# The first quad's maxima taken one batch ahead, and half of x1 normalised on ScalarE

## What was changed

In FIRST, SECOND and LOOP the lists gain max.4, take.4, mt.4 and mt_out.4, the maxima of quad 0 of the next batch; SECOND, LOOP and SEVENTH lose those of quad 0. ln1 is split: VectorE normalises tiles 0 and 1, and makes -mean*rstd for ScalarE, which normalises tiles 2 and 3; each half has its own semaphore. All lists have a new order and new banks. In the first batch the projections wait for the high halves of the weights, and for the low halves only ahead of the products that use them. The start has 16 dummy matmuls for 9. The diff, with the other lists left out and LOOP shortened:

```diff
 BANKS = 8
-WARM_UP = 9
+WARM_UP = 16
...
 LOOP_ORDER = """
-    v_out.0 v.0@4 take.1.0 take.0.0 ln1 max.1.0@5 max.1.9@0 take.1.9 max.0.0@6 qk.3@3 take.1.6 take.0.8 x1_lo.0
-    part_write.2.1 load_res x1_lo.1 part_write.3.0 take.1.2 part_write.2.0 take.0.2 qk.2@4 take.0.1 max.0.8@2 v.1@7 v.2@5
-    swish.0 max.1.6@1 take.0.9 x1t.0@3 x1t.1@4 swiglu.0 max.1.2@0 v.3@1 v_out.1 v_out.2 max.0.2@2 swish.1 part_write.3.1
...
-    exp.1.0@1 exp.1.1@4 exp.1.2@7 take.3.5 pv.0.1 pv.0.2 pv.0.3 take.3.1 part_write.0.1 max.3.1@2 exp.1.9@1 exp.1.8@3
-    max.3.9@4 max.3.0@7 take.3.9 max.3.7@6 take.3.0 qk.0@0 take.3.7 max.3.3@4 take.3.3 exp.2.4@2 exp.2.2@5 take.3.6
-    max.3.6@1 exp.2.7@7 qk.1@6 mt.3@2 pv.1.0@4 exp.2.1@2 mt_out.3 part_write.1.1 exp.2.5@7 exp.2.0@3 exp.2.6@5 exp.2.9@6
-    pv.1.1 nt.0@1 pv.1.2 exp.2.3@3 ffn_stats.0 part_write.1.0 ffn_stats.1 pv.1.3 exp.2.8@2 exp.3.7@5 part_write.0.0
-    exp.3.8@3 exp.3.6@1 exp.3.1@2 exp.3.0@6 exp.3.3@4 nt_out.0 nt.1@0 pv.2.0@5 ln2 pv.2.1 nt_out.1 nt_out.2 exp.3.2@2
-    exp.3.9@7 stack_read.0 exp.3.4@0 exp.3.5@3 pv.2.2 at.0@4 pv.3.0@6 pv.2.3 pv.3.1 pv.3.2 pv.3.3 nt.2@2 nt.3@0 wo.0.0@6
-    at.1@3 wo.1.0@2 nt_out.3 wo.0.1 wo.1.1 res_bias store
+    part_write.3.1 take.1.0 qk.3@4 v_out.0 v_out.1 take.1.2 max.1.0@0 ln1 v.0@5 v.1@1 take.1.7 take.1.5 max.1.8@4 x1_lo.0
+    max.1.2@3 x1_lo.1 max.1.7@7 qk.2@6 max.1.1@0 max.1.5@1 part_write.2.0 take.1.1 take.1.8 x1t.0@2 take.1.4 x1t.1@3 v.2@5
+    v_out.2 max.1.3@7 exp.0.9@6 exp.0.1@2 swish.0 exp.0.5@1 max.1.4@5 take.1.3 swiglu.0 up.0@3 swish.1 xsq swish.2 up.1@6
+    gate.0@1 up.2@2 gate.1@5 hidden_hi.0 swiglu.1 up.3@3 part_write.3.0 max.1.6@6 load_next take.1.6 hidden_hi.1 max.1.9@2
+    swish.3 gate.2@1 take.1.9 gate.3@4 part_write.2.1 hidden_hi.2 swiglu.2 up.4@3 swiglu.3 max.2.7@1 exp.0.0@2 exp.0.4@0
+    take.2.7 max.2.4@5 max.3.7@6 take.3.7 stack_read.1 take.2.4 up.5@7 swish.4 gate.4@1 mt_out.1 mt.1@4 v_out.3 hidden_hi.3
+    swish.5 swiglu.4 take.2.2 v.3@6 up.6@3 swish.6 max.2.9@4 swiglu.5 max.2.2@2 take.2.9 exp.0.8@5 exp.0.7@0 gate.5@6
+    hidden_hi.4 take.3.2 raise ssum@5 max.2.6@1 exp.0.3@0 max.3.2@7 exp.0.6@3 take.2.6 gate.6@6 hidden_hi.5 swiglu.6 up.7@0
+    exp.0.2@2 take.3.6 max.3.3@7 max.2.1@3 swish.7 take.3.3 max.3.6@5 down.0.0@4 gate.7@6 exp.1.9@5 take.2.5 max.2.8@2
+    exp.1.2@1 max.2.5@0 take.2.8 swiglu.7 down.0.1 pv.0.0@7 take.2.1 pv.0.1 pv.0.2 scale hidden_hi.6 take.2.3 pv.0.3
...
+    down.1.0@1 hidden_hi.7 mt_out.2 take.3.0 exp.1.1@2 max.3.0@6 down.1.1 down.0.4 max.3.1@2 max.3.4@5 exp.1.3@0 exp.1.8@3
+    max.3.5@7 down.1.2 down.0.5 max.3.9@6 take.3.4 take.3.5 take.3.1 exp.1.0@5 exp.1.5@0 qk.1@3 down.1.3 take.3.9
+    part_write.1.0 mt.3@7 qk.0@6 mt_out.3 exp.2.7@2 exp.1.4@3 exp.2.9@0 exp.2.0@7 down.1.4 down.0.6 down.1.5 ffn_sum.0
+    ffn_stats.0 down.0.7 down.1.6 ffn_sum.1 exp.2.5@5 ffn_stats.1 down.1.7 part_write.0.0 exp.2.1@3 exp.2.6@4 exp.2.3@2
+    exp.2.2@0 exp.2.8@7 pv.1.0@6 pv.1.1 pv.1.2 pv.1.3 ln2 exp.2.4@5 exp.3.1@3 exp.3.9@0 exp.3.7@1 exp.3.8@4 nt_out.0 nt.0@7
+    part_write.1.1 exp.3.6@2 pv.2.0@5 pv.2.1 nt_out.1 pv.2.2 take.4.7 take.4.0 nt_out.2 take.4.8 pv.2.3 exp.3.3@7 nt.1@3
+    exp.3.0@1 take.4.2 exp.3.5@5 exp.3.2@6 exp.3.4@0 max.4.0@4 take.4.3 max.4.7@2 max.4.8@7 take.4.4 nt_out.3 nt.2@1
+    max.4.3@3 max.4.2@5 pv.3.0@2 pv.3.1 take.4.1 pv.3.2 pv.3.3 max.4.4@0 max.4.1@6 at.0@1 take.4.6 nt.3@5 max.4.9@4
+    max.4.6@2 take.4.5 max.4.5@3 wo.0.0@0 take.4.9 at.1@7 wo.1.0@5 part_write.0.1 stack_read.0 wo.0.1 res_bias mt_out.4
+    wo.1.1 mt.4@2 store
 """
...
@@ -348,6 +348,7 @@
         stats = sb("stats", [P, TT, 6], F32)
         mean_var = sb("mean_var", [P, TT, 2], F32)
         var_eps = sb("var_eps", [P, TT], F32)
+        shift = sb("shift", [P, 2], F32)
         rstd = sb("rstd", [P, TT], F32)
         x1 = sb("x1", [P, TT, HID], F32)
         x1_hi = sb("x1_hi", [P, FT, SEQ], F16)
@@ -407,7 +408,8 @@
         moments_done = sem("moments_done")
         var_done = sem("var_done")
         rstd_done = sem("rstd_done")
-        x1_done = sem("x1_done")
+        x1_done = [sem(f"x1_done{u}") for u in range(2)]
+        shift_done = sem("shift_done")
         x1_hi_done = sem("x1_hi_done")
         tanh_done = sem("tanh_done")
         hidden_hi_done = sem("hidden_hi_done")
@@ -649,9 +651,11 @@
                         if t < 2 and leads(name, step, "qk"):
                             rg.wait_all_drained(pe, [("tx", f) for f in range(FT)], step)
                             if first:
-                                pe.wait_ge(w_lo_done, 1)
+                                pe.wait_ge(w_hi_done, 1)
                         col = HID * (t % 2) + P * (t // 2)
                         for w, xs in ((w_hi, x_hi), (w_hi, x_lo), (w_lo, x_hi)):
+                            if first and w is w_lo and t < 2 and leads(name, step, "qk"):
+                                pe.wait_ge(w_lo_done, 1)
                             for f in range(FT):
                                 mm = pe.matmul(bank[:, :], w[:, f, col:col + P], xs[:, f, :], start=(f == 0 and w is w_hi and xs is x_hi),
                                                stop=(f == FT - 1 and w is w_lo))
@@ -659,8 +663,10 @@
                     elif kind == "v":
                         t = step[1]
                         if first and leads(name, step, "v"):
-                            pe.wait_ge(w_lo_done, 2)
+                            pe.wait_ge(w_hi_done, 2)
                         for xs, w in ((x_hi, w_hi), (x_lo, w_hi), (x_hi, w_lo)):
+                            if first and w is w_lo and leads(name, step, "v"):
+                                pe.wait_ge(w_lo_done, 2)
                             for f in range(FT):
                                 mm = pe.matmul(bank[:, 0:HID], xs[:, f, P * t:P * (t + 1)], w[:, f, 2 * HID:3 * HID],
                                                start=(f == 0 and w is w_hi and xs is x_hi), stop=(f == FT - 1 and w is w_lo))
@@ -731,7 +737,7 @@
                             rg.filled(mm, ("wo", u, 0))
                     elif kind == "x1t":
                         u = step[1]
-                        at_least(pe, x1_done, TT, b, 2 * u + 2)
+                        at_least(pe, x1_done[u], 2, b, 2)
                         for f in range(FT):
                             for i in range(2):
                                 mm = pe.transpose(bank[:, HID * f + P * i:HID * f + P * (i + 1)],
@@ -843,6 +849,11 @@
                     elif kind == "at":
                         rg.wait_filled(act, step)
                         rg.drained(act.activation(attn_t[:, step[1], :], rg.bank(step)[:, :], ACT.Copy), step)
+                    elif kind == "ln1" and name != "LAST":
+                        at_least(act, shift_done, 1, b, 1)
+                        for t in (2, 3):
+                            act.activation(x1[:, t, :], z[:, t, :], ACT.Identity, bias=shift[:, t - 2:t - 1],
+                                           scale=rstd[:, t:t + 1]).then_inc(x1_done[1], 1)
                     elif kind == "x1t":
                         u = step[1]
                         rg.wait_filled(act, step)
@@ -1011,9 +1022,13 @@
                     elif kind == "ln1":
                         if name == "LAST":
                             u = step[1]
-                            normalise(b, 0, x1, x1_done, range(2 * u, 2 * u + 2), u + 1)
+                            normalise(b, 0, x1, x1_done[u], range(2 * u, 2 * u + 2), u + 1)
                         else:
-                            normalise(b, 0, x1, x1_done)
+                            at_least(dve, rstd_done, 2, b, 1)
+                            dve.sem_inc(dve_passed, 1)
+                            dve.scalar_tensor_tensor(out=shift[:, :], in0=mean_var[:, 2:4, 0], scalar=-1.0, in1=rstd[:, 2:4],
+                                                     op0=ALU.mult, op1=ALU.mult).then_inc(shift_done, 1)
+                            normalise(b, 0, x1, x1_done[0], range(2))
                     elif kind == "x1_lo":
                         u = step[1]
                         x1t = ("x1t", u)
@@ -1045,6 +1060,8 @@
                         u = step[1]
                         sums = ("down", u, 0)
                         rg.wait_filled(dve, sums)
+                        at_least(dve, x1_done[u], 2, b, 2)
+                        dve.sem_inc(dve_passed, 1)
                         rg.drained(dve.scalar_tensor_tensor(
                             out=z[:, 2 * u:2 * u + 2, :].rearrange("p t d -> p (t d)"), in0=rg.bank(sums)[:, :], scalar=ffn_scale[:, 0:1],
                             in1=x1[:, 2 * u:2 * u + 2, :].rearrange("p t d -> p (t d)"), op0=ALU.mult, op1=ALU.add), sums)
@@ -1108,7 +1125,8 @@
                     kind, b = step[0], it + iteration_offset(step)
                     first = isinstance(b, int) and b == 0
                     if kind == "res_bias":
-                        at_least(pool, x1_done, TT, b, 0)
```

(38 more changed lines are left out.)

57 lines of the change are left out of this document (29 added, 28 removed).

## What the kernel has to compute

```python
    qkv = x @ Wqkv + bqkv
    scores = jnp.einsum('bhid,bhjd->bhij', q, k) * scale
    scores = scores + alibi_causal_bias(s, NUM_HEADS)
    attn = jax.nn.softmax(scores, axis=-1)
    out = jnp.einsum('bhij,bhjd->bhid', attn, v)
    return out @ Wo + bo
...
    up = jnp.einsum('bsd,ed->bse', x, wu)
    gate = jnp.einsum('bsd,ed->bse', x, wg)
    hidden = jax.nn.silu(up) * gate
    return jnp.einsum('bse,de->bsd', hidden, wd)
...
    x = _layernorm(x + _L0_attn_ref(x, L0_attn_Wqkv, L0_attn_bqkv, L0_attn_Wo, L0_attn_bo), axis=-1)
    x = _layernorm(x + _L0_ffn_ref(x, L0_ffn_W_up, L0_ffn_W_gate, L0_ffn_W_down), axis=-1)
```

## Where the time went without the edit

| | |
|---|---|
| time, median of 3 | 623.12 us (622.21 to 624.27) |
| the profiled execution's own time | 622.82 us |
| its span | 621.1 us |
| busy: TensorE (PE) | 565.9 us, 91% |
| busy: VectorE (DVE) | 478.6 us, 77% |
| busy: ScalarE (ACT) | 394.1 us, 63% |
| busy: GpSimd (POOL) | 310.1 us, 50% |

### Profiler output for the unedited kernel

How to read it: one execution, slowest core, us unless ns; L and a number is a source line. 1 busy time by engine, 2 the same in 40 slices (tenths; PEclk the granted TensorE clock), 3 DMA queues, 4 the chain that set the end, 5 groups by cost and what they waited for, 6 DMA issues and landing times.

```text
span 621.1 us, 12958 instructions
## 1 busy us (share of the span) xinstructions
PE 565.9 (91%) x4110; PEld 291.2 (47%) x4110; DVE 478.6 (77%) x1630; ACT 394.1 (63%) x677; POOL 310.1 (50%) x532
## 2 busy tenths in 40 slices
PE   4747979999999999999999999999999998999995
...
DVE  4179757997499947997499947997499947895666
ACT  4353874479555993479555993479555993279462
...
PEclk8675999999999999999989999999999999799998
...
GB/s 112 153 301 27 70 71 26 146 2 39 102 159 16 2 135 35 142 3 50 90 161 13 3 128 42 140 3 50 90 167 8 2 138 50 88 3 3 35 1 35
DMA packets 36433, 44.13 MB, mean 71 GB/s; under 512 B 5509, under 2 KB 32510, under 8 KB 36362
## 3 DMA queue, kind: packets, MB, share of 16 engines
...
## 4 chain that ended last, share of the span: by engine, by line
PE 55%; DVE 19%; ACT 15%; issue 8%; DMA 2%; POOL 1%; SPq 0%; DVEq 0%; POOLq 0%; ACTq 0%
PE bank L751 14%; ACT probs L838 9%; PE bank L763 8%; PE bank L704 8%; DVE bank L971 6%; PE bank L677 6%; PE bank L693 5%; PE bank L728 3%; PE bank L656 3%; DVE x L891 2%; ACT qk_parts L819 2%; DVE neg_max L971 2%; DVE z L1006 2%; ACT qk_rest L821 2%; DMA xin<-x_dram 1%
## 5 line engine op out<-in xcount | busy, mean ns | idle before, releaser
L971 DVE CUSTOM_DVE_ANT_0 bank<-bank,causal_wide 128x256 f32<-128x256 f32 (+3 forms) x512 | 234.9, 520 | 10.7 <-PE bank L677 10.3
L838 ACT ACTIVATE probs<-bank,exp_scale 128x512 f32<-128x512 f32 x320 | 195.6, 727 | 17.9 <-PE bank L693 17.4
L1102 POOL TENSOR_SCALAR_AFFINE_SELECT probs<-probs 128x256 f32<-128x256 f32 (+1 forms) x320 | 121.2, 386 | 63.6 <-ACT probs L838 59.9
L1152 POOL TENSOR_TENSOR hidden_lo<-hidden,hidden_hi 128x512 f16<-128x512 f32 (+1 forms) x72 | 75.4, 1051 | 110.7 <-ACT hidden_hi L869 110.2
L677 PE MATMUL bank<-k_stack,q_stack 62*128 62x256 f16 (+3 forms) x512 | 94.8, 311 | 6.1 <-DVE neg_max L971 5.5
L857 ACT ACTIVATE gating<-bank,tanh_scale 128x512 f32<-128x512 f32 (+1 forms) x72 | 45.7, 638 | 72.4 <-PE bank L751 72.3
L693 PE MATMUL bank<-q_stack,k_stack 64*128 64x256 f16 (+3 forms) x512 | 83.3, 305 | 7.9 <-DVE neg_max L971 3.3
L704 PE MATMUL bank<-probs,v_ones 128*32 128x512 f32 (+3 forms) x1024 | 84.9, 440 | 3.5 <-POOL probs L1102 3.5
L971 DVE DVE_READ_ACCUMULATOR2_ANT neg_max<- 128x1 f32 x512 | 71.0, 139 | 0.0
L763 PE MATMUL bank<-tern_down,hidden_hi 128*128 128x256 f16 x256 | 62.3, 275 | 0.4 <-POOL hidden_lo L1152 0.3
L763 PE MATMUL bank<-tern_down,hidden_lo 128*128 128x256 f16 x256 | 61.6, 273 | 0.0
...
## 6 DMA issues: line engine op xcount, KB each, us to landing
...
q_stack<-max_parts SPq DMA_DIRECT2D x128, 2.0 KB
```

The lines of the kernel that those rows point to most:

```text
L838: rg.drained(act.activation(probs[:, g % 2, n, :], rg.bank(step)[:, :], ACT.Exp, scale=exp_scale[:, 0:1]), step)
L971: taken = dve.tensor_tensor_reduce(scores, scores, causal_wide[:, SEQ - width:SEQ], -1.0, LOWEST_START, ALU.add, ALU.min, neg_max[:, g, at ...
L1102: return pool.affine_select(out=v, in_=v, compare_op=ALU.is_ge, fill=0.0, base=0, pattern=([[0, blocks]] if blocks > 1 else []) + [[1, P]] ...
L1152: pool.tensor_tensor(hidden_lo[:, m, tokens], hidden[:, m % 2, tokens], hidden_hi[:, m, tokens], ALU.subtract).then_inc(hidden_split, 1)
```

## On the chip

Faster: a run takes 3.7% less time than it did.

The changed kernel takes 599.33 us (median of 4 runs, 597.66 to 603.87) against 623.05 us, a ratio of 0.963 (95% interval 0.957 to 0.969). Its profiled execution took 597.66 us, with a span of 595.6 us.

What follows compares the result with a forecast made beforehand. The prediction took TensorE to bound what the moved maxima return: 2.4 us plus half a microsecond at the boundary, about 2.9 us for six batches, 17 us in all. 623 - 17 = 606 us, between 590 and 624.

Steps and rivals of the forecast that it cites:

- the 9.6 us of maxima: VectorE's full phase: one quad's maxima, moved out of it, were said to cost 9.6 us of VectorE per quad.
- about a quarter: Share of the moved maxima's 9.6 us estimated to stay as gain, TensorE being busy already: 2.4 us a batch.
- 2.9 us for each of six batches, 17 us: Whole gain forecast: 2.4 us from the moved maxima plus half a microsecond at the boundary per batch, 17 us in all.
- the boundary: Batch boundary, where TensorE waits 2.6 us in three times; splitting ln1 was to return half a microsecond a batch.
- ScalarE's spread load: Quad 0's exponentials can start with the batch, spreading ScalarE's load; no size was given.
- Half a microsecond a batch from the split of ln1: At the batch boundary, moving two of four normalisations off VectorE returns at most about 1 us; half a microsecond was counted.
- The sum: Forecast total for the kernel: 623 - 17 = 606 us, counting six batches; the start may give or take 2 us.
- the thin phase: Last 20 us of a batch, where VectorE has 11.5 us free; the moved maxima's 9.6 us were to fit barely.
- the strongest way to the other side: Batch end: maxima waiting for the next stack delay VectorE's closing chain, 2 us on six batches, 635 us; slower, chance 0.17.

Runs made afterwards that it cites:

- Closer pairs: Kernel before, the two units of some pairs exchanged in the lists so more neighbouring maxima and exponentials use different halves of TensorE's rows; 623.15 us, ratio 0.9985.

## Looking back

### Why the prediction was right in its size, and where its steps missed

**The main cause.** In each of the six steady periods (from one batch's sum ahead of the layer norm to the next's) the old order let two engines hold TensorE up, each in its own stretch: VectorE while it made the maxima of all four quads, and ScalarE while it made most of the exponentials at a stretch late in the batch. Cutting VectorE's maxima to 128 columns shortened the old period of 69.65 us by 1.8 us, halving ScalarE's exponentials by 1.1 us, both by 3.1 us, to 66.5 us. The changed kernel reaches 66.9 us without leaving any work out, and there the same two cuts, one at a time, give 0.5 us and nothing: it hardly waits for these engines any more. That much is shown.

Not all of the 2.75 us per period, 16.5 us of the gain, is shorter waiting, though. The new order also packs TensorE's own line closer. Its stream, the time in which at least one matmul's columns flow, fell from 57.3 to 56.2 us a period. Changes between matmuls on the full array, on half of its rows and on 32 columns fell from 58 to 49 a period, and each delays the next matmul by 0.09 to 0.10 us; nine of them make some 0.9 us. That leaves about 0.8 us for shorter waits and other gaps. Closer pairs alone, in the old order, shortened the stream by 0.6 us and the period by 0.2, so a tighter line seems to pay only where the two engines are out of its way. How the two go together is argued: no run changed the number of such changes alone.

The last period gives 8.3 us more: it makes only three quads' maxima, as the first batch's part of the lists has taken over a quad without getting longer (98.3 to 97.3 us up to its layer norm's sum). The quad isn't free at the start: with the move alone, in the old order and with the old start, that part grew by 7.9 us to 106.2 us. So the new start and order paid for it; no run tells their parts apart.

- *TensorE bounds what the 9.6 us of maxima can return; about a quarter stays.* Right in kind, and now shown from both sides. With the maxima cut to 128 columns VectorE's busy time fell by 9.9 us a period, and that bought only 1.8 us in the old order, although VectorE showed 9.9 of 10 us busy; and when neighbouring matmuls of the changed kernel were put on the same half of TensorE's rows, 3.7 us more of stream cost 2.8 us a period and the kernel took 625.9 us. The quarter itself rested on no row.
- *2.9 us for each of six batches, 17 us.* Measured 2.75 us and 16.5 us. The size was right, but its split was not: the prediction gave 2.4 us to VectorE and 0.5 us to the boundary, and mentioned ScalarE's spread load without a price. In the old order the runs price VectorE at 1.8 us and ScalarE at 1.1 us, so ScalarE is a missing term, and TensorE's closer line is another. That the sum met the measured size is in part luck.
- *Half a microsecond a batch from the split of ln1.* This step failed. With all four tiles of x1 back on VectorE the changed kernel took 596.68 us, no longer than with the split (599.33 us). TensorE's wait for x1, which the split was to shorten, was 5.1 us over six periods before; without the split, but in the new order, it is 1.6 us.
- *The sum had no term for the last batch.* This is the largest miss: 8.3 us, which is why 599.3 us came for 606. One quad's maxima moved out of the last list and into the first. The move alone doesn't show that much: in the old order it took 2.3 us off the last period, with the waits behind the moved maxima still in it. Two other terms were measured. The cut of the maxima to 128 columns took 5.0 us off the last period in the old order, and TensorE's stream in it, counted at 2.4 columns per ns throughout, fell by 2.8 us with the change (53.7 to 50.9). The clock has a share in the first of them and in the 8.3 us. In the kernel before, the granted clock fell from 2.4 to 1.2 GHz for 6.8 us of the last period, behind 12.1 us in which TensorE was busy for 9.72. In the changed kernel it fell for 3.4 us of the last period, and with the cut not at all. One fall of 3.4 us in a steady period of the kernel before (316.6 to 320.0 us) made that period 70.3 us, where its neighbours take 69.5. By that, as an estimate, 0.8 of the 8.3 us and 1.6 of the 5.0 us are the clock's. How the rest of the 8.3 us divides stays open.
- *They fit in the thin phase, barely; the strongest way to the other side is that maxima which wait for the next stack hold up the end of the batch.* They fit with more room than the prediction said: it added the two rows of the maxima to 9.6 us a quad, but these overlap, and together they keep VectorE busy for 242.35 us, 7.6 us a quad. Free time of VectorE is not enough, though. With the move alone in the old order the kernel took 667.65 us, 6.7 us more per batch, for the 2 us that the prediction gave this way. The maxima did hold up the end of the batch, but not by waiting for the stack: TensorE waited 35 us in six periods for VectorE's maxima and what stands behind them, none of it for a transfer, and the granted clock then fell to 1.2 GHz for 48 of the 458 us. In the new order, where maxima, exponentials and the chain that ends the batch are mixed anew, hardly any of these waits is left (0.2 us for the maxima in six periods): a batch's exponentials start 10.4 us after the sum ahead of the first layer norm instead of 32.5, and the load of the next stack's keys is issued 14 us ahead of that sum instead of 10.

The runs leave open whether a new order without the move could have come as far; such an order would have to be searched afresh and was not tried. They also don't tell the 1.1 us by which TensorE's stream got shorter from the easing of the other engines: with VectorE's maxima cut and the lists as they were, the old stream fell by 0.7 us, to 56.5.
